# Row maxima turned on VectorE instead of TensorE, one mask matmul fewer per batch, new job places in a graph-attention kernel

### What does this kernel compute?

```python
q = heads(x @ Wq); k = heads(x @ Wk); v = heads(x @ Wv)
scores = jnp.einsum('bhnd,bhmd->bhnm', q, k) / sqrt_dk
scores = jnp.where(adj.astype(bool)[:, None], scores, -jnp.inf)
attn = jax.nn.softmax(scores, axis=-1)
out = jnp.einsum('bhnm,bhmd->bhnd', attn, v)
out = out.transpose(0, 2, 1, 3).reshape(b, n, d)
x = _layernorm(x + jax.nn.relu(out) @ Wo, axis=-1)
```

### Which lines change?

The row maxima are written as float32r at once, into a tile of 128 rows and 32 columns per group, of which 16 are used. VectorE transposes this tile in blocks of 32x32, as a new job `max_t` of its own; TensorE's transpose and ScalarE's negating copy go, and the row in `k_pack` holds -1 instead of 1. After the transpose the maxima lie in four blocks of 32 rows, so four transfers lay them out instead of one. Of the 32 S^T tiles of a batch 7 get their mask by matmul (6, 7, 10, 15, 23, 30, 31) instead of 8 (6, 7, 14, 15, 22, 23, 30, 31); the others get a seed. Without the transposes of the maxima in TensorE's table the short jobs alternate over their two banks in another order. Some jobs get other positions.

```diff
-SEEDED = (0, 1, 2, 3, 4, 5)
+UNSEEDED = (6, 7, 10, 15, 23, 30, 31)
...
-             ("turn", 3, 1), ("x", 0, 3), ("adj", 1, 2), ("max", 0, 1), ("pack", 0, 2), ("store", 0, -1),
+             ("turn", 3, 1), ("adj", 1, 2), ("max", 0, 1), ("x", 0, 3), ("pack", 0, 2), ("store", 0, -1),
...
-EXTRA = [(0, "den", 1, 0, -1), (0, "pv", 0, 0, 0), (1, "max_t", 1, 0, 0), (1, "x_t", 0, 0, 2), (3, "pv", 0, 1, 0),
-         (4, "out", 0, 0, -1), (7, "out", 0, 1, -1), (8, "out", 1, 0, -1), (8, "out", 1, 1, -1), (8, "x_t", 1, 0, 2),
...
-         (14, "qk", 1, 1, 2), (15, "pv", 1, 0, 0), (17, "den", 0, 0, 0), (17, "max_t", 0, 0, 1), (17, "pv", 1, 1, 0),
+EXTRA = [(0, "den", 1, 0, -1), (0, "pv", 0, 0, 0), (1, "x_t", 0, 0, 2), (3, "pv", 0, 1, 0), (4, "out", 0, 0, -1),
+         (6, "out", 0, 1, -1), (8, "out", 1, 0, -1), (8, "out", 1, 1, -1), (8, "x_t", 1, 0, 2), (10, "pv", 0, 2, 0),
...
+         (15, "pv", 1, 0, 0), (17, "den", 0, 0, 0), (17, "pv", 1, 1, 0), (19, "v", 0, 0, 1), (20, "v", 0, 1, 1),
...
-SCALAR_EXTRA = [(-1, "evac", 1, -1), (1, "max_t", 1, 0), (1, "x_t", 0, 2), (9, "x_t", 1, 2), (11, "evac", 0, 0),
-                (12, "qk", 0, 2), (15, "qk", 1, 2), (16, "rows", 0, -1), (17, "max_t", 0, 1), (20, "v", 0, 1),
-                (22, "rows", 1, -1), (23, "rows", 2, -1), (24, "v", 1, 1), (27, "qk", 2, 2), (28, "rows", 3, -1),
+SCALAR_EXTRA = [(-1, "evac", 1, -1), (1, "x_t", 0, 2), (9, "x_t", 1, 2), (11, "evac", 0, 0), (13, "qk", 0, 2),
+                (15, "qk", 1, 2), (16, "rows", 0, -1), (19, "rows", 1, -1), (20, "v", 0, 1), (23, "rows", 2, -1),
+                (24, "v", 1, 1), (27, "qk", 2, 2), (28, "rows", 3, -1), (31, "qk", 3, 2)]
...
-VECTOR_EXTRA = [(-1, "turn", 1, -1), (1, "invert", 1, -1), (1, "spread", 1, -1), (2, "x_t", 0, 2), (6, "out", 0, -1),
-                (8, "stats", 0, -1), (9, "out", 1, -1), (9, "x_t", 1, 2), (10, "stats", 1, -1), (12, "mask", 0, 2),
-                (12, "mask", 1, 2), (13, "mean", 0, -1), (13, "qk", 0, 2), (15, "shift", 0, -1), (15, "qk", 1, 2),
+VECTOR_EXTRA = [(-1, "max_t", 1, 0), (-1, "turn", 1, -1), (1, "invert", 1, -1), (1, "spread", 1, -1),
+                (2, "x_t", 0, 2), (6, "out", 0, -1), (6, "mask", 0, 2), (8, "stats", 0, -1), (9, "out", 1, -1),
+                (9, "x_t", 1, 2), (10, "stats", 1, -1), (12, "mask", 1, 2), (13, "mean", 0, -1), (13, "qk", 0, 2),
+                (15, "max_t", 0, 1), (15, "shift", 0, -1), (15, "qk", 1, 2), (17, "turn", 0, 0),
...
-        row_max = [sb(f"row_max{p}", [P, G, HG, NT], F32) for p in range(2)]
-        neg_max = [sb(f"neg_max{g}", [HG * NT, P], F32R) for g in range(G)]
+        row_max = [sb(f"row_max{g}", [P, DK], F32R) for g in range(G)]
+        max_t = [sb(f"max_t{g}", [P, DK], F32) for g in range(G)]
...
-            return sum(i % (2 * NT) in SEEDED for i in range(n))
+            return sum(i not in UNSEEDED for i in range(n))
...
-                wait_apart(sp, max_copied, b.count(2, g + 1), sp_passed)
-                sp.dma_start(q_pack[b.parity][ROWS:ROWS + 1, g * HG:(g + 1) * HG, :].bitcast(F32),
-                             neg_max[g][:, :].bitcast(F32)).then_inc(max_laid[b.parity][g], 16)
+                wait_apart(sp, max_turned, b.count(2, g + 1), sp_passed)
+                row = q_pack[b.parity][ROWS:ROWS + 1, g * HG:(g + 1) * HG, :].bitcast(F32)
+                for q in range(P // DK):
+                    sp.dma_start(row.rearrange("o h (t q r) -> o q (h t) r", q=P // DK, r=DK)[:, q, :, :],
+                                 max_t[g][q * DK:q * DK + HG * NT, :]).then_inc(max_laid[b.parity][g], 16)
...
-            def max_transposed(b, g, _, bank):
-                wait(pe, max_done, b.count(TILES, NT * HG * (g + 1)))
-                pe.transpose(bank[0:HG * NT, 0:P], row_max[b.parity][:, g, :, :].rearrange("p h t -> p (h t)"),
-                             ident[:, :]).then_inc(max_t_ready, 1)
...
-            def copy_max(b, g, bank):
-                act.wait_ge(max_t_ready, b.count(2, g + 1))
-                wait(act, max_laid[b.plus(-1).parity][g], b.plus(-1).count_of_parity(16, 16) if b.off else 0)
-                act.mul(neg_max[g][:, :], bank[0:HG * NT, 0:P], -1.0).then_inc(max_copied, 1)
...
+                if n % (NT * HG) == 0:
+                    wait(dve, max_turned, b.count(2, g - 1))
+                    if b.off == 0:
+                        dve.wait_ge(zeroed_max, G)
                 wait_apart(dve, scores_ready, b.count(TILES, n + 1), dve_passed)
                 dve.tensor_tensor_reduce(ps_s[n % 2][:, :], ps_s[n % 2][:, :], mask[b.parity][:, t, :], 1.0, -3.0e38,
-                                         ALU.add, ALU.max, row_max[b.parity][:, g, i, t:t + 1]
+                                         ALU.add, ALU.max, row_max[g][:, i * NT + t:i * NT + t + 1]
                                          ).then_inc(max_done, 1)
+
+            def turn_max(b, g):
+                if b.off:
+                    dve.wait_ge(max_laid[b.plus(-1).parity][g], b.plus(-1).count_of_parity(64, 64))
+                wait_apart(dve, max_done, b.count(TILES, NT * HG * (g + 1)), dve_passed)
+                dve.transpose(max_t[g][:, :], row_max[g][:, :].bitcast(F32)).then_inc(max_turned, 1)
...
-                pool.memset(k_pack[p][ROWS:P, :, :].bitcast(F32), 1.0).then_inc(ones_row_made, 1)
+                pool.memset(k_pack[p][ROWS:P, :, :].bitcast(F32), -1.0).then_inc(ones_row_made, 1)
```

More of the change, by code:

```diff
@@ L137 @@
                 (-1, "v", 0, 1, 1), (-1, "v", 1, 0, 1), (-1, "v", 1, 1, 1), (11, "qk", 0, 0, 2), (12, "qk", 0, 1, 2),
[2 rows of a table removed]
[L141 to L145, removed]
[2 rows of a table added]
@@ L147 @@
+EXTRA_LAST = [(-1, "den", 1, 0, -1), (1, "pv", 0, 0, 0), (2, "pv", 0, 1, 0), (4, "out", 0, 0, -1),
+              (7, "out", 0, 1, -1), (8, "out", 1, 0, -1), (9, "pv", 0, 2, 0), (10, "out", 1, 1, -1),
+              (11, "pv", 0, 3, 0), (15, "pv", 1, 0, 0), (17, "den", 0, 0, 0), (18, "pv", 1, 1, 0),
+              (23, "pv", 1, 2, 0), (23, "pv", 1, 3, 0), (24, "out_first", 0, 0, 0), (24, "out_first", 1, 0, 0),
+              (30, "den", 1, 0, 0)]
 EXTRA_END = [(2, "out", 0, 0, -1), (12, "out", 0, 1, -1), (19, "out", 1, 0, -1), (26, "out", 1, 1, -1)]
@@ L149 @@
 SHORT = [(job, part, rel) for _, job, part, piece, rel in EXTRA if job != "pv" and piece == 0]
-SCALAR_EXTRA = [(-1, "evac", 1, -1), (1, "max_t", 1, 0), (1, "x_t", 0, 2), (9, "x_t", 1, 2), (11, "evac", 0, 0),
-                (12, "qk", 0, 2), (15, "qk", 1, 2), (16, "rows", 0, -1), (17, "max_t", 0, 1), (20, "v", 0, 1),
-                (22, "rows", 1, -1), (23, "rows", 2, -1), (24, "v", 1, 1), (27, "qk", 2, 2), (28, "rows", 3, -1),
-                (31, "qk", 3, 2)]
+SCALAR_EXTRA = [(-1, "evac", 1, -1), (1, "x_t", 0, 2), (9, "x_t", 1, 2), (11, "evac", 0, 0), (13, "qk", 0, 2),
+                (15, "qk", 1, 2), (16, "rows", 0, -1), (19, "rows", 1, -1), (20, "v", 0, 1), (23, "rows", 2, -1),
+                (24, "v", 1, 1), (27, "qk", 2, 2), (28, "rows", 3, -1), (31, "qk", 3, 2)]
@@ L156 @@
 SCALAR_EXTRA_FIRST = [(-1, "x_t", 0, 2), (11, "x_t", 1, 2), (12, "qk", 0, 2), (14, "qk", 1, 2), (25, "qk", 2, 2)]
 SCALAR_EXTRA_SECOND = [(-1, "x_t", 0, 2), (-1, "x_t", 1, 2), (-1, "v", 0, 1), (-1, "v", 1, 1), (2, "qk", 3, 1),
-                       (12, "qk", 0, 2), (14, "qk", 1, 2), (17, "max_t", 0, 1), (28, "qk", 2, 2), (31, "qk", 3, 2)]
-SCALAR_EXTRA_LAST = [(-1, "evac", 1, -1), (1, "max_t", 1, 0), (12, "evac", 0, 0), (21, "rows", 0, -1),
-                     (25, "rows", 1, -1), (28, "rows", 2, -1), (29, "rows", 3, -1)]
+                       (12, "qk", 0, 2), (14, "qk", 1, 2), (28, "qk", 2, 2), (31, "qk", 3, 2)]
@@ L164 @@
+SCALAR_EXTRA_LAST = [(-1, "evac", 1, -1), (12, "evac", 0, 0), (21, "rows", 0, -1), (25, "rows", 1, -1),
+                     (28, "rows", 2, -1), (29, "rows", 3, -1)]
 SCALAR_EXTRA_END = [(0, "evac", 1, -1), (9, "rows", 0, -1)]
@@ L174 @@
 GPSIMD_EXTRA_END = [(19, "rstd", 0, -1)]
-VECTOR_EXTRA = [(-1, "turn", 1, -1), (1, "invert", 1, -1), (1, "spread", 1, -1), (2, "x_t", 0, 2), (6, "out", 0, -1),
-                (8, "stats", 0, -1), (9, "out", 1, -1), (9, "x_t", 1, 2), (10, "stats", 1, -1), (12, "mask", 0, 2),
-                (12, "mask", 1, 2), (13, "mean", 0, -1), (13, "qk", 0, 2), (15, "shift", 0, -1), (15, "qk", 1, 2),
-                (17, "turn", 0, 0), (17, "invert", 0, 0), (18, "spread", 0, 0), (24, "mask", 2, 2),
-                (25, "mask", 3, 2), (31, "qk", 2, 2), (31, "qk", 3, 2)]
+VECTOR_EXTRA = [(-1, "max_t", 1, 0), (-1, "turn", 1, -1), (1, "invert", 1, -1), (1, "spread", 1, -1),
+                (2, "x_t", 0, 2), (6, "out", 0, -1), (6, "mask", 0, 2), (8, "stats", 0, -1), (9, "out", 1, -1),
+                (9, "x_t", 1, 2), (10, "stats", 1, -1), (12, "mask", 1, 2), (13, "mean", 0, -1), (13, "qk", 0, 2),
+                (15, "max_t", 0, 1), (15, "shift", 0, -1), (15, "qk", 1, 2), (17, "turn", 0, 0),
```

(35 more changed lines are left out.)

### What did one profiled run look like?

How to read it: one execution, slowest core, us unless ns; L and a number is a source line. 1 busy time by engine, 2 the same in 40 slices (tenths; PEclk the granted TensorE clock), 3 DMA queues, 4 the chain that set the end, 5 groups by cost and what they waited for, 6 DMA issues and landing times.

```text
span 722.0 us, 12642 instructions
## 1 busy us (share of the span) xinstructions
PE 694.8 (96%) x3736; PEld 411.0 (57%) x3736; DVE 575.9 (80%) x1498; ACT 581.6 (81%) x1137; POOL 517.4 (72%) x416
## 2 busy tenths in 40 slices
PE   7899999999999999999999999999999999999994
PEld 6655656556655655665565566556556655645442
DVE  4687788888888888888888888888887887878764
ACT  4059888989798888989888898988979798888852
POOL 4007986868798687879868787886878788687600
PEclk9999999999999999999999999999999999999998
DMA  8777565566748555674855768475566757445201
GB/s 237 157 175 176 140 118 143 155 121 170 173 97 212 124 151 130 163 170 107 198 133 152 133 158 168 115 197 128 152 140 148 175 118 193 112 119 90 73 16 59
DMA packets 98947, 102.80 MB, mean 142 GB/s; under 512 B 40000, under 2 KB 66112, under 8 KB 98880
## 3 DMA queue, kind: packets, MB, share of 16 engines
q1 hardware_dynamic: 97792, 100.95, 58.8%
q10 hardware_dynamic: 1088, 1.05, 0.4%
HBM read 34.60 MB, written 8.39 MB: 60 GB/s over the span
## 4 chain that ended last, share of the span: by engine, by line
PE 82%; DVE 8%; issue 4%; ACT 3%; DMA 2%; SPq 0%; POOLq 0%; POOL 0%; DVEq 0%; ACTq 0%
PE ps_st L509 18%; PE ps_pv L525 16%; PE ps_s L490 15%; PE ps_short L565 10%; PE ps_short L606 8%; PE ps_short L578 6%; DVE ps_s L760 5%; PE ps_short L544 4%; PE ps_st L513 3%; PE ps_short L554 2%; ACT probs_t L664 1%; DVE lo_q L774 1%; ACT ps_st L676 1%; DMA k_pack<-lo_k 1%; DMA probs_t<-in_wk 1%
## 5 line engine op out<-in xcount | busy, mean ns | idle before, releaser
L760 DVE CUSTOM_DVE_ANT_0 ps_s<-ps_s,mask 128x512 f32<-128x512 f32 x512 | 351.6, 698 | 96.2 <-PE ps_s L490 94.2
L664 ACT ACTIVATE probs_t<-ps_st 128x512 f32<-128x512 f32 x512 | 301.9, 597 | 92.6 <-PE ps_st L509 74.3
L897 POOL TENSOR_TENSOR probs_sum<-probs_sum,probs_t 128x512 f32<-128x512 f32 x240 | 305.5, 1303 | 17.8 <-ACT probs_t L664 13.4
L490 PE MATMUL ps_s<-k_pack,q_pack 96*128 96x512 f32 x512 | 226.5, 442 | 4.4 <-DMA k_pack<-lo_k 2.3
L509 PE MATMUL ps_st<-q_pack,k_pack 97*128 97x512 f32 x512 | 225.5, 444 | 2.2 <-ACT ps_st L676 1.8
L676 ACT CAST ps_st<-mask_t 128x512 f32<-128x512 bf16 x368 | 219.1, 596 | 3.3 <-DMA mask_t<-mask 0.9
L897 POOL TENSOR_TENSOR probs_sum<-probs_t 128x512 f32<-128x512 f32 x120 | 150.1, 1280 | 84.9 <-ACT probs_t L664 84.9
L509 PEld LDWEIGHTS ps_st<-q_pack,k_pack 97*128 97x128 f32 x512 | 96.4, 189 | 116.2 <-ACT ps_st L676 85.4
L525 PE MATMUL ps_pv<-probs_t,v_sb 128*32 128x512 f32 x1024 | 132.9, 602 | 0.0
L490 PEld LDWEIGHTS ps_s<-k_pack,q_pack 96*128 96x128 f32 x512 | 99.0, 193 | 20.5 <-DVE row_max L760 6.0
L903 POOL TENSOR_TENSOR rstd<-var_eps,minus_half 128x4 f32<-128x4 f32 x16 | 16.3, 1017 | 85.4 <-DVE var_eps L839 85.4
(11 more groups left out here) (108 smaller groups left out, 758.1 us busy)
## 6 DMA issues: line engine op xcount, KB each, us to landing
adj_in<-in_adj SPq DMA_DIRECT2D x32, 512.0 KB, 3.7
q_pack<-hi_q SPq DMA_DIRECT2D x64, 256.0 KB, 4.2
k_pack<-hi_k SPq DMA_DIRECT2D x64, 256.0 KB, 5.4
q_pack<-lo_q SPq DMA_DIRECT2D x32, 256.0 KB, 4.0
k_pack<-lo_k SPq DMA_DIRECT2D x32, 256.0 KB, 5.9
x_in<-in_x SPq DMA_DIRECT2D x30, 256.0 KB, 3.0
y<-in_x SPq DMA_DIRECT2D x15, 512.0 KB, 4.0
out<-y SPq DMA_DIRECT2D x15, 512.0 KB, 3.2
```

The costliest lines, as they stand in the source:

```text
L490: pe.matmul(ps_s[n % 2][:, :], q_pack[b.parity][0:ROWS, g * HG + i, t * P:(t + 1) * P], k_pack[b.parity][0:ROWS, g * HG + i, :], start=Tru ...
L664: act.activation(probs_t[:, slot_of(g, t), i, :], ps_st[n % ST_BANKS][:, :], ACT.Exp, scale=SCALE).then_inc(probs_ready, 1)
L760: dve.tensor_tensor_reduce(ps_s[n % 2][:, :], ps_s[n % 2][:, :], mask[b.parity][:, t, :], 1.0, -3.0e38, ALU.add, ALU.max, row_max[b.parity ...
L897: ins = pool.tensor_tensor(probs_sum[g][:, i, :], so_far[:, i, :], probs_t[:, slot_of(g, t), i, :], ALU.add)
```

### What were the times without the change?

| | |
|---|---|
| time, median of 3 | 723.82 us (722.69 to 724.67) |
| the profiled execution's own time | 723.77 us |
| its span in the profile | 722.0 us |
| busy, TensorE (PE) | 694.8 us, 96% |
| busy, VectorE (DVE) | 575.9 us, 80% |
| busy, ScalarE (ACT) | 581.6 us, 81% |
| busy, GpSimd (POOL) | 517.4 us, 72% |
| chain that ended last | PE 82%, DVE 8%, issue 4%, ACT 3%, DMA 2% |

### What did the forecast say?

TensorE was taken to bound the steady periods; 3.7 us of masks and 3.5 us of transposes made 7.2 us, less 1.2 us given back, so 717.8 us from 723.8, 8 times in 10 between 713.5 and 722.5.

### What happened to the run time?

Run time went down by 1.7%.

The changed kernel took 710.82 us (median; 710.59 to 712.96), the kernel before 723.8 us. The ratio is 0.9827, 95% interval 0.9811 to 0.9843: faster by 1.7%, some 12.5 us. The forecast was 717.8 us with a range from 713.5; the direction was right, and the gain is about twice what the sum gave.

The account below looks back on a forecast made before the run.

Parts of the forecast that it names:

- the sum: Work leaving TensorE's queue: 3.7 us for one mask matmul per batch plus 3.5 us for 32 transposes, 7.2 us in all.
- the pricing of what left: On TensorE, each mask matmul was taken at 0.23 us and each transpose of the maxima at 0.11 us.
- nearly all that leaves TensorE's queue leaves the time: In the steady periods TensorE, busy 41.81 of 42.30 us, sets the time, so removing its work should shorten the run.
- The give-back on VectorE: Transpose before the turn of the sums and mask at position 6: 0.08 us per batch lost, 1.2 us in all.
- The rival outcome: Late maxima at the start and position 6's mask delay TensorE 9.6 us in all, giving 726.2 us; slower had chance 0.13.

### Why the forecast gain was half of the measured one

The forecast was 717.8 us, a gain of 6.0; the kernel took 710.82 us. Its direction was right, and so was TensorE as the engine that sets the steady periods on the whole (41.81 of 42.30 us busy before). The step that failed is the pricing of what left: one flat price per instruction, read from the distance of two starts at one place (0.11 us for a transpose of the maxima, 0.23 us for a mask), times the number of instructions. In the traces the same instruction costs between 0.00 and 0.34 us, by what stands beside it and by what bounds its stretch. With it failed the step that nearly all that leaves TensorE's queue leaves the time: in two stretches of the period TensorE's matmuls do not set the pace. That is the main cause of the gap: per period, 0.37 us were forecast and 0.91 measured, in these parts:

- **The transpose of the maxima at position 17: forecast 0.11, measured 0.34 us a period.** It stood between the sums and P V, both matmuls with 32 columns of weights. Moving this one transpose behind P V, with all the work kept, made the kernel before faster by about 5.3 us (717.79 us), and taking both transposes away took it to 716.54 us. That the place costs is shown. That it is a change of the array's shape is an inference: nothing was waited for, and the weight loads of P V, which begin 0.43 us ahead of its first matmul where the sums stand right before it (402.66 and 403.09 in the changed kernel), began only with that matmul behind the transpose (both 370.82 in the kernel before). The Trainium skill says of this, under "TensorEngine Tiling (Array Packing)", Key Properties, that changing the tiling mode, not just the tile, drains TensorE. The trace fits this, with 0.31 to 0.34 us for the transpose between the two stretches, but no row shows the mode that the transpose ran in.
- **The transpose at position 1: forecast 0.11, measured 0.00.** Here the stretch from the sums to the first output job lasts 6.04 us whatever TensorE does in it, because the output job waits for sums that VectorE turns, inverts and spreads and for the product on GpSimd, which ended 0.14 to 0.15 us ahead of it.
- **The mask put at tile 10: forecast 0.23, measured 0.00**, for the same reason; it lies in the same 6.04 us. With this mask moved to tile 22 the period grew by 0.24 us, at the same number of masks.
- **The masks taken away at tiles 14 and 22: forecast 0.23 each; 0.24 us at 22 as forecast, but 0.33 us at 14 together with the output job moved from position 7 to 6.** At 14 neither works alone: the new choice of masked tiles alone gained 0.01 us there and the new places alone 0.08 us, since the score tile behind waits for VectorE to read its bank. With the output job ahead of that score tile the wait is filled. Putting only this job back in the changed kernel cost 0.33 us there, and the time went to 717.96 us. The forecast gave this move no term.
- **The give-back on VectorE: forecast 0.08 us a period, measured none.** VectorE's busy time rose from 575.9 to 588.2 us while the kernel got faster. Its 32 transposes, 0.21 us each, make 6.6 us of that, and VectorE still waited for the sums behind them. The jobs that make the mask take 15.2 us more (59.3 instead of 44.1): the one moved to position 6 took 1.29 to 1.46 us in most periods, where it had taken 0.42. The rival outcome (later maxima and this mask job hold up TensorE by 0.6 us a period) did not come.

So per period 0.34 + 0.24 + 0.33 = 0.91 us, and over the 13.5 periods between the first sums and the last full one (the forecast multiplied by 16) 12.18 us in the two traces. A net count of instructions (one mask, two transposes) could not give this: the two moves that added or removed work in the stretch from the sums to the output job were worth nothing, and more than half of what the masks gave (0.33 of 0.57 us) hung on a job that was moved by one position.

Two terms were not in the forecast at all, and it is luck that they nearly cancel. Behind the last full period the changed kernel loses 1.72 us, with TensorE's clock down to half (0.68 and 0.50 in two stretches of 2 us) after waits for ScalarE's seeds (last section). Ahead of the first sums it is 2.42 us ahead in the profiled executions, where TensorE's granted clock from 20 to 60 us was 0.91 before and 1.00 after. Of six other kernels, with parts of the change and without, one showed no such dip there or earlier and the others one to three, so this part can't be put down to a line of the change and stays open. The runs of the kernel before alone spread from 721.28 to 725.41 us, with a mean granted clock from 0.996 down to 0.990.

### What carries over to other kernels?

Price an instruction where it stands, not by its kind: find for each stretch the wait that ends last, and count only what is removed from stretches that the engine itself bounds. Where two engines pass a pair of banks to and fro, as TensorE and VectorE do here, taking work away did nothing until another job filled the wait, so read the positions that a diff moves as closely as the work that it removes. Look for a lone transpose between two stretches of matmuls with 32 columns of weights: moved behind them, this one gave back 0.31 us a period.

### What did the hardware show unexpectedly?

Here the choice of the tiles that get a mask from TensorE cost it its clock in one place near the end. Behind the last full period there are no projections for later batches, and ScalarE's exponentials and seeds set the pace. Where tile 22 gets a seed of ScalarE instead of a mask from TensorE, TensorE waited for ScalarE twice in a row and stood idle for half of a stretch of 2 us. The changed kernel, first the two waits, then the stretches (us, then busy PE, PEld, DVE, ACT, POOL, clock, DMA, GB/s):

```profile
643.88 0.50 PE L511 MATMUL ps_st<-q_pack,k_pack 97*128 97x512 f32 x1 [0.48 <-ACT ps_st L672]
645.37 0.50 PE L511 MATMUL ps_st<-q_pack,k_pack 97*128 97x512 f32 x1 [0.77 <-ACT ps_st L672]
...
641.60:643.60 2.00, 1.80 (x12) 0.68 (x4) 1.59 (x5) 1.11 (x3) 2.00 (x2) 1.00 0.15 26
643.60:645.60 2.00, 0.95 (x3) 0.53 (x4) 1.74 (x9) 2.00 (x5) 0.01 (x1) 1.00 0.00 0
645.60:647.60 2.00, 2.00 (x9) 0.68 (x12) 1.40 (x7) 1.94 (x5) 1.02 (x1) 0.68 0.04 8
647.60:649.60 2.00, 2.00 (x10) 0.59 (x3) 1.16 (x4) 0.40 (x1) 1.95 (x2) 0.50 0.00 0
```

and the same place with the mask of tile 10 at tile 22, where the first wait stays and the mask matmul comes in place of the second:

```profile
647.35 0.50 PE L511 MATMUL ps_st<-q_pack,k_pack 97*128 97x512 f32 x1 [0.48 <-ACT ps_st L672]
648.15 0.39 PE L515 MATMUL ps_st<-mask_t,ident_bf 128*128 128x512 bf16 x1
...
645.60:647.60 2.00, 1.52 (x9) 0.93 (x6) 1.59 (x5) 1.39 (x3) 1.50 (x2) 1.00 0.00 0
647.60:649.60 2.00, 2.00 (x12) 1.01 (x15) 1.70 (x10) 2.00 (x5) 0.06 (x1) 1.00 0.00 0
```

Behind the two waits the granted clock fell to 0.50 (1.2 instead of 2.4 GHz); with the first wait alone it stayed at 1.00. The 21 us around it took 22.78 us in the first case and 20.53 us in the second. P V, which takes 0.97 to 1.00 us from its start to the next matmul elsewhere, took 1.87 us in the slow part. In all three kernels whose tile 22 has a seed the clock fell at this place, and in none of the five where TensorE adds its mask.
